# A two-layer perceiver on one core: expert layers computed for two chosen experts of each token instead of all eight

## The edit

The two layers become 32 jobs (layer, group), all of layer 0 first, still three at a time. A job ends with the choice of two experts for each token. Jobs are gathered into four parts: groups 0 to 7 and 8 to 15 of layer 0, groups 0 to 11 and 12 to 15 of layer 1. When the last job of a part has chosen, the kernel counts the tokens of each expert ("sort"), gives each (token, choice) pair a row in a table in HBM in which every expert begins at a multiple of 128 rows, and GpSimd scatters the normalised tokens there with indirect DMAs. A part of n groups has 2n + 7 tiles of 128 rows. For each tile SyncE reads the expert's number, loads that expert's weights into one of five buffers and the rows of the tile, and the tile is transposed, passed through one expert, and stored. When all tiles of a part are stored, GpSimd gathers two rows for each token and VectorE adds them to x with the two weights. A job of layer 1 begins when its group is mixed; each layer's jobs load their context. The bias of the second expert product comes with the weights instead of a matmul. The priorities of the scheduler are new.

```diff
+NJ = 2 * NG
...
+JOBS = [(l, g) for l in range(2) for g in range(NG)]
+NUMBER = {job: n for n, job in enumerate(JOBS)}
...
+PARTS = ((0, 0, 8), (0, 8, 16), (1, 0, 12), (1, 12, 16))
...
+def tiles_in(p):
+
+    return 2 * (PARTS[p][2] - PARTS[p][1]) + E_N - 1
...
+TILE0 = [sum(tiles_in(k) for k in range(p)) for p in range(NP + 1)]
...
+NW, NX, NXT, NH, NTH, NY, NR = 5, 4, 3, 3, 2, 4, 2
...
+    def attention(n):
+        (l, g), p = JOBS[n], n - STREAMS
+        x_from = [("mix", NUMBER[0, g], 0, DVE)] if l else []
...
+    def experts(p):
+        l, jobs = PARTS[p][0], PART_JOBS[p]
+        add("sort", p, 0, *[("route", n, 0, DVE) for n in jobs])
...
+            add("wload", p, t, ("sort", p, 0, DVE), *old("tdown", NW, DVE))
+            add("xload", p, t, ("scat", jobs[-1], 1, POOL), *old("tT", NX, VACT))
+            add("tT", p, t, ("xload", p, t, SP), act=old("tup", NXT, PE))
+            slot = old("tdown", NH, PE)
+            add("tup", p, t, ("tT", p, t, VACT), ("wload", p, t, SP), act=old_h(NTH) if l == 0 else slot,
+                dve=slot)
+            add("tdown", p, t, ("tup", p, t, step_parts("tup", p, t)[-1][0]), dve=old("ystore", NY, SP))
+            add("ystore", p, t, ("tdown", p, t, DVE))
+        for n in jobs:
             for m in range(2):
...
+                add("gath", n, m, ("ystore", p, tiles_in(p) - 1, SP), *([("mix", ENDS[END_AT[n] - NR], 0, DVE)] if END_AT[n] >= NR else []))
+            add("mix", n, 0, ("gath", n, 1, POOL), ("route", n, 0, VACT))
+            if l:
+                add("xstore", n, 0, ("mix", n, 0, DVE))
...
-        w13 = sb("w13", [128, E_N, 512])
-        w2a = sb("w2a", [128, E_N, 2, 128])
-        w1 = sb("w1", [128, E_N, 512])
-        w2b = sb("w2b", [128, E_N, 4, 128])
-        b2 = sb("b2", [E_N, 128])
+        blob = [sb(f"blob{k}", [128, max(BLOB)]) for k in range(NW)]
...
-            for dst, src in ((w13[:, :, :], w13_d), (w2a[:, :, :, :], w2a_d)):
-                sp.dma_start(dst, src).then_inc(experts0_in, 16)
-            sp.wait_ge(experts0_in, 16 * EXPERT_LOADS)
-            for dst, src in ((w1[:, :, :], w1_d), (w2b[:, :, :, :], w2b_d)):
-                sp.dma_start(dst, src).then_inc(experts1_in, 16)
-            for what, g in loads:
...
+                elif kind == "wload":
+
+                    q = TILE0[n] + m
+                    k = q % NW
+                    l = PARTS[n][0]
+                    sp.wait_ge(sort_step, SORT_N * n + SORT_N)
+                    wait(sp, y_done, q + 1 - NW)
+                    e = sp.value_load(expert[n][0:1, m:m + 1], min_val=0, max_val=E_N - 1)
+                    sp.dma_start(blob[k][:, 0:BLOB[l]],
+                                 blob_d[l][bass.ds(e, 1), :, :].rearrange("e p f -> (e p) f")).then_inc(blob_in[k], 16)
+                elif kind == "xload":
+
+                    q = TILE0[n] + m
+                    sp.wait_ge(rows_out[n], 32 * len(PART_JOBS[n]))
+                    wait(sp, xgT_done, q + 1 - NX)
+                    sp.dma_start(xg[:, q % NX, :], rows_d[n % 2][128 * m:128 * m + 128, :]).then_inc(xg_in[q % NX], 16)
+                elif kind == "ystore":
+
+                    q = TILE0[n] + m
+                    sp.wait_ge(y_done, q + 1)
+                    sp.dma_start(made_d[n % 2][128 * m:128 * m + 128, :], yt[:, q % NY, :]).then_inc(y_out[q % NY], 16)
+                elif kind == "xstore":
+                    sp.wait_ge(mix_step, 3 * END_AT[n] + 3)
+                    sp.dma_start(out_d[JOBS[n][1]], xall[:, JOBS[n][1], :]).then_inc(x_out, 16)
+            sp.wait_ge(x_out, NG * 16)
...
+                elif kind == "scat":
+
+                    p = PART_OF[l, g]
+                    pool.wait_ge(sort_step, SORT_N * p + 9)
+                    pool.wait_ge(rows_clear, 32)
+                    k = 2 * (g - PARTS[p][1]) + m
+                    pool.indirect_dma_start(out=rows_d[p % 2], out_offset=bass.IndirectOffsetOnAxis(ap=row[p][:, k:k + 1], axis=0),
+                                            in_=xnall[:, g, :], in_offset=None).then_inc(rows_out[p], 16)
+                elif kind == "gath":
+
+                    p = PART_OF[l, g]
+                    for k in range(NY):
+                        pool.wait_ge(y_out[k], 16 * len(range(k, TILE0[p + 1], NY)))
+                    e = END_AT[n]
+                    wait(pool, mix_step, 3 * (e - NR) + 3)
+                    k = 2 * (g - PARTS[p][1]) + m
+                    pool.indirect_dma_start(out=yb[:, e % NR, m, :], out_offset=None, in_=made_d[p % 2][0:128 * tiles_in(p), :],
+                                            in_offset=bass.IndirectOffsetOnAxis(ap=row[p][:, k:k + 1], axis=0)
+                                            ).then_inc(yb_in[e % NR], 16)
...
+                elif kind == "sort":
+
+                    p, jobs = n, PARTS[n][2] - PARTS[n][1]
+                    pe.wait_ge(jscaled_done, 3 + NP)
+                    pe.wait_ge(route_step, route_at(max(PART_JOBS[p]) + 1))
+                    cols = E_N * jobs
+                    nc.tensor.matmul(ps[:, 0:cols], c("before"), either[p][:, :, :], start=True, stop=False)
+                    nc.tensor.matmul(ps[:, 0:cols], c("ones"), counted[p][:, 0:jobs, :], start=False, stop=True)
+                    nc.tensor.matmul(ps[:, cols:cols + E_N], c("ones"), counted[p][:, jobs, :], start=True,
+                                     stop=True).then_inc(full, 1)
+                elif kind == "tT":
+                    q = TILE0[n] + m
+                    pe.wait_ge(xg_in[q % NX], 16 * (q // NX) + 16)
+                    nc.tensor.transpose(ps[:, 0:128], xg[:, q % NX, :], ident).then_inc(full, 1)
+                elif kind == "tup":
+                    q = TILE0[n] + m
+                    pe.wait_ge(blob_in[q % NW], 16 * (q // NW) + 16)
+                    pe.wait_ge(xgT_done, q + 1)
                     for k in range(4):
-                        ins = nc.tensor.matmul(ps[:, k * 128:k * 128 + 128], wt[:, m, k * 128:k * 128 + 128],
-                                               xnT[s][:, :], start=True, stop=True)
+                        ins = nc.tensor.matmul(ps[:, k * 128:k * 128 + 128], blob[q % NW][:, k * 128:k * 128 + 128],
+                                               xgT[:, q % NXT, :], start=True, stop=True)
                     ins.then_inc(full, 1)
-                elif kind == "down":
-                    wt, nk = (w2a, 2) if l == 0 else (w2b, 4)
-                    semaphore, n, k = read(("up", s, l, m))
-                    pe.wait_ge(semaphore, i * n + k)
+                elif kind == "tdown":
+                    q = TILE0[n] + m
+                    nk = 4 if PARTS[n][0] else 2
+                    wait_h(pe, n, m)
                     for k in range(nk):
-                        ins = nc.tensor.matmul(ps[:, 0:128], HT[s][m % SLOTS][:, k * 128:k * 128 + 128],
-                                               wt[:, m, k, :], start=(k == 0), stop=(k == nk - 1))
+                        ins = nc.tensor.matmul(ps[:, 0:128], hT[:, q % NH, k * 128:k * 128 + 128],
+                                               blob[q % NW][:, 512 + 128 * k:640 + 128 * k], start=(k == 0), stop=(k == nk - 1))
...
+                    nc.vector.max(top8[s][:, :], logits).then_inc(route_step, 1)
...
+                    nc.vector.tensor_tensor(gap[:, n:n + 1], top8[s][:, 0:1], top8[s][:, 1:2],
+                                            ALU.subtract).then_inc(route_step, 1)
+                    nc.vector.max_index(at8[s][:, :], top8[s][:, :], logits).then_inc(route_step, 1)
...
+                    dve.wait_ge(route_step, base + 4)
+                    nc.vector.tensor_tensor(either[p][:, h, :], chosen[p][:, h, 0, :], chosen[p][:, h, 1, :],
+                                            ALU.add).then_inc(route_step, 1)
...
+                elif kind == "sort":
...
+                    dve.wait_ge(sort_step, base + 8)
+                    nc.vector.tensor_copy(row[p][:, :], row_f[:, 0:jobs, :].rearrange("p g a -> p (g a)")).then_inc(sort_step, 1)
...
+                elif kind == "tdown":
+                    q = TILE0[n] + m
+                    wait_full(dve, step)
+                    wait(dve, y_out[q % NY], 16 * (q // NY))
+                    if PARTS[n][0]:
+                        nc.vector.tensor_tensor(yt[:, q % NY, :], ps[:, 0:128], blob[q % NW][:, 1028:1156],
+                                                ALU.add).then_inc(y_done, 1)
...
-                elif kind == "down":
...
-                    dve.wait_ge(x_done[s], i * 21 + 10 * l + 2 + m)
-                    nc.vector.scalar_tensor_tensor(xs[s][:, :], ps[:, 0:128], comb[s][:, m:m + 1], xs[s][:, :],
-                                                   ALU.mult, ALU.add).then_inc(x_done[s], 1)
...
+                elif kind == "mix":
...
+                    nc.vector.scalar_tensor_tensor(share[:, n, :], c(f"pair{l}"), tanh_gap[:, n:n + 1], c(f"mid{l}"), ALU.mult,
```

(153 more changed lines are left out.)

1028 lines of the change are left out of this document (525 added, 503 removed).

## The computation

```python
# layer 0 experts: two of four groups, then the two best experts in them
scores = jax.nn.softmax(x @ gate_w.T, axis=-1)
topk_ids, topk_w = _grouped_topk(scores)
...
gu = jnp.einsum('th,eih->tei', x, w13_weight)
gate, up = (gu[..., :INTER], gu[..., INTER:])
act = jax.nn.silu(gate) * up
act = act * combine[:, :, None]
out = jnp.einsum('tei,ehi->th', act, w2_weight)
...
# layer 1 experts: the two best of eight
logits = flat_x @ W_router + b_router
top_vals, top_idx = jax.lax.top_k(logits, TOP_K)
...
for e in range(NUM_EXPERTS):
    h = jax.nn.relu(flat_x @ W1[e] + b1[e])
    y = h @ W2[e] + b2[e]
    w = router_weights[:, e] * expert_mask.astype(x.dtype)
    final_output = final_output + y * w[:, None]
```

## The kernel as it stood

| what | value |
|---|---|
| median of 3 runs (lowest, highest) | 1132.23 us (1127.01, 1132.87) |
| span of the profiled execution | 1131.3 us |
| PE (TensorE matmul) busy | 1068.6 us, 94% |
| DVE (VectorE) busy | 816.9 us, 72% |
| ACT (ScalarE) busy | 768.2 us, 68% |
| POOL (GpSimd) busy | 510.8 us, 45% |
| chain of work that ended last | PE 61%, DVE 14%, ACT 12%, issue 4%, DMA 4%, POOL 3% |
| HBM read, written | 27.05 MB, 1.05 MB |
| one load of 514 KB (context of a group), issue to landing | 3.8 us |
| one store of 64 KB (output of a group), issue to landing | 1.6 us |

### One profiled run, no edit

How to read it: one execution, slowest core, us unless ns; L and a number is a source line. 1 busy time by engine, 2 the same in 40 slices (tenths; PEclk the granted TensorE clock), 3 DMA queues, 4 the chain that set the end, 5 groups by cost and what they waited for, 6 DMA issues and landing times.

```text
span 1131.3 us, 32601 instructions
## 1 busy us (share of the span) xinstructions
PE 1068.6 (94%) x11880; PEld 912.1 (81%) x11880; DVE 816.9 (72%) x2769; ACT 768.2 (68%) x2449; POOL 510.8 (45%) x714
## 2 busy tenths in 40 slices
PE   7596989999999999999999999999999999999898
PEld 5365978888878879788887888889888788888698
DVE  3354886777778876796778678686877767688675
ACT  5584377767586678759567875858757876866842
POOL 5357334246455345453542645344453444443430
PEclk9888999999999999999999999999999999999899
DMA  7720000000020000010000000001000000000000
GB/s 230 258 58 20 1 2 1 7 25 23 4 76 2 2 25 4 24 41 21 4 25 20 24 23 3 5 20 42 23 20 4 2 2 4 2 5 2 2 3 7
DMA packets 17739, 30.19 MB, mean 27 GB/s; under 512 B 2216, under 2 KB 14640, under 8 KB 16944
## 3 DMA queue, kind: packets, MB, share of 16 engines
q1 hardware_dynamic: 15280, 27.06, 7.7%
q10 hardware_dynamic: 2304, 1.05, 0.3%
HBM read 27.05 MB, written 1.05 MB: 25 GB/s over the span
## 4 chain that ended last, share of the span: by engine, by line
PE 61%; DVE 14%; ACT 12%; issue 4%; DMA 4%; POOL 3%; SPq 1%; DVEq 0%; ACTq 0%; POOLq 0%
PE bank L1008 13%; PE bank L1016 13%; PE bank L901 7%; PE bank L894 4%; ACT P L1056 4%; PE bank L914 4%; PE bank L976 3%; PE bank L868 3%; PE bank L861 3%; ACT PT L1067 3%; PE bank L993 2%; DVE P L1343 2%; DMA maskb<-mask_in 1%; ACT P L1059 1%; PE bank L982 1%
## 5 line engine op out<-in xcount | busy, mean ns | idle before, releaser
L1008 PE MATMUL bank<-xnT,w 128*128 128x128 f32 x2048 | 259.5, 278 | 0.9 <-DVE P L1346 0.6
L1008 PEld LDWEIGHTS bank<-xnT,w 128*128 128x128 f32 x2048 | 242.4, 193 | 7.1 <-issue 3.6
L1067 ACT COPY PT<-bank 128x512 f32<-128x512 f32 x256 | 151.1, 595 | 37.7 <-PE bank L901 36.2
L901 PE MATMUL bank<-cst,P 128*128 128x128 f32 x1024 | 156.9, 282 | 3.4 <-ACT P L1059 1.5
L1056 ACT ACTIVATE P<-P,nmax 128x257 f32<-128x257 f32 x256 | 131.9, 517 | 29.9 <-DVE nmax L1215 29.3
L901 PEld LDWEIGHTS bank<-cst,P 128*128 128x128 f32 x1024 | 116.3, 144 | 31.0 <-issue 16.7
L1059 ACT ACTIVATE P<-bank,nmax 128x257 f32<-128x257 f32 x256 | 124.4, 500 | 21.9 <-DVE nmax L1219 21.4
L1016 PE MATMUL bank<-w2b,P 128*128 128x128 f32 x1024 | 131.5, 276 | 1.6 <-DVE P L1353 1.6
L1215 DVE CUSTOM_DVE_ANT_0 P<-bank,maskb,mscale 128x257 f32<-128x257 f32 x256 | 113.6, 480 | 24.1 <-PE bank L894 22.7
L1016 PEld LDWEIGHTS bank<-w2b,P 128*128 128x128 f32 x1024 | 122.2, 192 | 3.9 <-issue 2.3
L1363 DVE SCALAR_TENSOR_TENSOR xs<-bank,comb,xs 128x128 f32<-128x128 f32 x256 | 87.4, 342 | 45.4 <-PE bank L1016 40.9
(11 more groups left out here) (134 smaller groups left out, 2248.8 us busy)
## 6 DMA issues: line engine op xcount, KB each, us to landing
ctxT<-ctx_in SPq DMA_DIRECT2D x16, 514.0 KB, 3.8
maskb<-mask_in SPq DMA_DIRECT2D x64, 128.5 KB, 2.8
w<-w_in SPq DMA_DIRECT2D x2, 2048.0 KB, 8.4
w2b<-w2b_in SPq DMA_DIRECT2D x1, 2048.0 KB, 13.9
wsq<-wsq_in SPq DMA_DIRECT2D x1, 1032.0 KB
xin<-x_in SPq DMA_DIRECT2D x16, 64.0 KB, 1.9
w2a<-w2a_in SPq DMA_DIRECT2D x1, 1024.0 KB, 11.1
out<-xs ACTq DMA_DIRECT2D x16, 64.0 KB, 1.6
```

Source lines behind the costliest of these rows:

```text
L901: ins = nc.tensor.transpose(ps[:, k * 128:k * 128 + 128], P[s][:, 2 * m + k // 2, (k % 2) * 128:(k % 2) * 128 + 128], ident)
L1008: ins = nc.tensor.matmul(ps[:, k * 128:k * 128 + 128], wt[:, m, k * 128:k * 128 + 128], xnT[s][:, :], start=True, stop=True)
L1067: nc.scalar.copy(PT[:, place, m % 2 * 512:m % 2 * 512 + 512], ps[:, :]).then_inc(pt_done[s], 1)
```

## Expected

The prediction took TensorE, 97% busy in the steady stretch, as the bound: 798 us of work at 93 to 94% busy gives 853 us, plus 20 us at the beginning and 20 at the end, 893; it forecast 890 us, between 835 and 955.

## Timing with the edit

Change in run time: -6.3%.

The changed kernel takes 1061.75 us (median of 4 runs, 1060.03 to 1063.41) against 1132.55 us before: a ratio of 0.937, 95% interval 0.934 to 0.940. It is faster by 6.3%, 71 us, where 21%, about 240 us, was forecast.

What follows compares the result with a forecast made beforehand.

Steps and rivals of the forecast that it cites:

- the prediction's rule: TensorE, stretch between the ends: expected busy 93 to 94% of it, turning 798 us of work into about 853 us.
- The step that failed: TensorE, 97% busy in the steady stretch, taken as the bound: 297 us of expert products go, the rest stays 93 to 94% busy.
- the forecast's sum: Whole kernel: 853 us between the ends, 20 us lost at the beginning, 20 us idle at the end, 893 us.
- 15 tiles behind the last job: End of kernel: the part of four groups passes 15 tiles, some 30 us of TensorE already counted, plus 20 us idle.
- The sum itself: TensorE's busy time: 1068.6 us, less 297 us of expert products, plus 26 us for 92 transposes, about 798 us.
- The start: Beginning of the kernel: loses about 20 us, as before the change.
- ScalarE at about 714 us: ScalarE's busy time: 768 us, less 79 us of expert work, plus 25 us for 92 copies, about 714 us.
- The rival in the prediction: SyncE's and GpSimd's in-order queues hold attention behind waiting transfers; at 70% TensorE busy, 1140 us; chance of slower 0.04.

## Review

### Why the prediction was wrong: the products stood in TensorE's waits

The direction was right, the size was not: 890 us was forecast, between 835 and 955, and 1061.75 us measured. The main cause is that the expert products cost the kernel before far less than their busy time. With them dropped out of its finished order, it took 1095.35 instead of 1132.7 us: rows of 463 us of TensorE's busy time were worth 37 us. With an order made anew without them it took 1006.05 us against 1133.9, which makes them worth 128 us. Attention alone, three jobs at a time, took 891 to 1095 us in the four orders that ran; by the prediction's rule (605 us of TensorE work, 93 to 94% busy) it would take about 650 us.

**The step that failed.** The prediction took TensorE to be the bound because it was 97% busy in the steady stretch, took 297 us of its work away, and let the rest run at 93 to 94% busy. But without the products TensorE is busy 325 of those 450 us, and waits for exponentials, layer norms and sums of attention. Three jobs are under way, each engine follows a fixed order, and each job is a chain through all engines. Attention alone leaves every engine partly idle (in the changed kernel's order TensorE is busy 81% of it, ScalarE 72%), and going from three to four jobs, each in an order made for it, took it from 959 to 816 us. So a good part of the 94% was filler in the waits of these chains, not a limit. In the changed kernel TensorE is 86% busy up to the end of attention, 785 of 910 us. In the terms of the forecast's sum (893 us against a span of 1060.4 us): TensorE's busy time is 876 instead of 798 us, its idle time up to the end of attention 125 instead of 75 us, and behind it 60 instead of 20 us.

**Where the 71 us come from.** Medians of four kernels split the change in three:

| step | time | difference |
|---|---|---|
| kernel before | 1132.7 us | |
| its expert products dropped, order kept | 1095.4 us | -37 us |
| attention alone in the changed kernel's order, with its shorter choice of experts | 891.5 us | -204 us |
| the changed kernel: sort, scatters, 92 tiles, gathers | 1061.8 us | +170 us |

The saving comes from the new order of the jobs, in which attention alone ends 204 us sooner. How much of that is the order of the layers, how much the new priorities and how much the shorter choice was not tried. It belongs to these two orders above all: when the scheduler made an order for attention alone, the two kernels took 1006.05 and 959.34 us, 47 us apart. The split is that of the orders that were built, and another order could split the 71 us another way. The expert work in its new form gives 170 us back. Only 26 us of those lie under attention, where the last residual sum moved from 884.2 to 909.9 us.

**The stage behind attention.** The prediction had 15 tiles behind the last job and 20 us of idle time. The trace has 37 tiles, 150 us, and TensorE busy for 91 of them. The part of twelve groups closes with job 28 of 32, its 24 scatters run on GpSimd from 827 to 878 us, and attention is over at 910 us. From 925 to 1000 us a tile takes 3.4 us, and what sets the pace is TensorE's order: each down product follows right behind its tile's up product and waits 1.1 to 1.5 us for the activation. In another order of the same work, where the down products did not wait, 19 tiles came 2.6 us apart. Over the whole stage a tile takes 4.1 us: from 1000 us on the clock is 0.73, and the last gathers and stores follow. What sets the pace of those last 61 us was not tried. With most weight loads of the second layer cut to a quarter the kernel took 1048.67 us, 13 us less, so the DMA engines, busy 0.75 from 925 to 1000 us, explain little of it.

**The smaller terms.** TensorE's busy time was put at 798 us and is 875.6. The tiles have 16 of the difference (208 instead of 192 us); the rest is about 62 us of attention's matmuls. The sum itself is one reason: it took the busy time of the products' rows off the engine's, but matmuls of different rows overlap, and in the kernel before TensorE's rows add up to 1262 us where the engine was busy 1068.6. With the products dropped and the order kept its busy time fell by 283 us, not by 463. The clock is another: its mean fell from 0.983 to 0.929 of full speed. How the 62 us divide between the two is open. The start lost 10 us instead of 20. ScalarE at about 714 us was right, 700.8.

**The rival in the prediction.** That GpSimd's and SyncE's queues hold attention back until it is slower than before did not come about: all scatters, gathers and tiles cost attention 26 us. But scatters issued one at a time did hold back the tiles: for the part of twelve they took 51 us, and its first rows were loaded behind them.

**What was tried against this.** It is not true that any TensorE work is free. With the expert work dropped out of the changed kernel's finished order and the value projections issued four times, 172 us of added busy time added 154 us to the total: at that place TensorE's work did set the pace. And parts of eight and eight groups in the second layer, which put 23 of its tiles under attention instead of 9, took 1098.76 us: the tiles ran as a dense block, and attention behind them had TensorE 66% busy at a clock of 0.75 and ended 47 us later, in an order that was also new. Which work is free looks like a matter of its place in the order; that was not tested by itself. Another price for one load, in the scheduler alone, moved the end of attention from 910 to 1067 us with the same work. What the best order of this kernel would be stays open; four jobs with the expert work on chip were not tried.

The Trainium skill, Perfetto Trace Analysis, section "Optimization Strategy", says that a kernel with several regimes may gain from interleaving them. The two traces agree: interleaved, 463 us of products cost 37 us net; in a stage of their own, 37 tiles take 150 us. The run with parts of eight and eight does not: more tiles ran under attention, and it took 37 us longer. The same page, section "Identifying the Most-Contended Engine", would optimise the engine with the highest occupancy first, though it warns that matmul busy time is a poor measure of how close TensorE is to its roofline. Here the rule alone misleads: TensorE was that engine at 94%, and dropping products whose rows have 43% of its busy time (463 of 1068.6 us) gave 3.3% with the order kept and 11% with an order made anew.

### What to carry to other kernels

An engine that is 97% busy need not be the bound: if part of its work is ready at any time and the rest hangs on long chains, the ready part fills the waits, and taking it away leaves the waits. Before pricing a removal by busy time, ask what paces what is left; dropping the work and running what is left shows it, once with the order kept and once with a new one, with an eye on the clock, which fell here when TensorE was left waiting. Work that is collected into a batch may end behind the work that hid it, and is then paid at the price of its own latency.

### What the runs showed of the hardware

With the expert work dropped, 3632 matmul instructions of it, and the order of the rest kept, the mean granted clock of the kernel before fell from 0.983 to 0.809 of full speed; it has two levels, 1.2 and 2.4 GHz, so more of the run passed at the lower one. TensorE had been busy 97% of the steady stretch before and 72% after. The Trainium skill, TensorE: Matmul & The Clock Gate, section "What's actually happening", says that the gate follows how busy TensorE has been of late; the trace agrees. At the lower level a transpose of the attention took 0.26 us and at the higher one 0.16 us, so the clock gives back part of what a removal takes away; some 65 us of the 1095 us here, by an estimate from the chain that ended last (450 us of TensorE work, 38% of the time at the lower level).

An indirect DMA of 128 rows holds GpSimd for about 1 us (median 950 ns for a gather, 983 ns for a scatter), 126 us for the 128 of them (62.1 + 63.9).
